# Attention experts sorted by rank, the four rarest computed in two pairs of 64 gathered rows each

**Profiler page.** One profiled execution on the slowest core, in us unless ns is written; L12 is line 12 of the kernel. 1 busy time (PEld: TensorE's weight loads), 2 busy tenths in 40 slices (PEclk: granted clock), 3 DMA queues, 4 the chain that ended last, 5 costly groups with the idle time before them and its releaser, 6 DMA issues.

```text
span 467.8 us, 7857 instructions
## 1 busy us (share of the span) xinstructions
PE 429.8 (92%) x2897; PEld 333.3 (71%) x2897; DVE 234.8 (50%) x676; ACT 136.0 (29%) x396; POOL 41.6 (9%) x75
## 2 busy tenths in 40 slices
PE   7999999990668989999999999999999999999996
PEld 6698746980167779797977979776878898385392
DVE  6644465459982261656576665757641551111112
ACT  2312324122110201354453544534112233122121
POOL 3000010001220010010101101021120000000000
PEclk9999999996679999999999999999999999999999
DMA  8999599921002202657696975636600099999900
GB/s 306 388 423 349 239 384 403 378 85 54 1 1 90 91 1 90 266 186 278 240 382 229 353 248 247 223 114 222 255 1 0 2 379 423 420 421 419 424 32 22
DMA packets 17761, 106.06 MB, mean 227 GB/s; under 512 B 3219, under 2 KB 5139, under 8 KB 6851
## 3 DMA queue, kind: packets, MB, share of 16 engines
q1 hardware_dynamic: 17442, 105.65, 58.1%
q10 hardware_dynamic: 288, 0.02, 0.0%
HBM read 105.40 MB, written 0.26 MB: 226 GB/s over the span
## 4 chain that ended last, share of the span: by engine, by line
PE 75%; DVE 12%; issue 6%; POOL 3%; ACT 3%; DVEq 1%; POOLq 0%
PE ps L952 12%; PE ps L940 10%; PE ps L1323 6%; PE ps L1332 6%; PE ps L1512 6%; PE ps L1364 6%; PE ps L928 3%; PE ps L963 2%; PE ps L982 2%; PE ps L1380 2%; PE ps L972 2%; PE ps L1096 2%; PE ps L1385 2%; PE ps L996 1%; PE ps L936 1%
## 5 line engine op out<-in xcount | busy, mean ns | idle before, releaser
L928 PE MATMUL ps<-ident 128*128 128x128 f32 x372 | 49.7, 290 | 2.7 <-POOL ident L555 2.7
L928 PEld LDWEIGHTS ps<-ident 128*128 128x128 f32 x372 | 47.4, 204 | 4.7 <-POOL ident L555 2.7
L952 PEld LDWEIGHTS ps<-y_t,ew 128*128 128x128 f32 x352 | 39.9, 192 | 1.7 <-issue 1.7
L952 PE MATMUL ps<-y_t,ew 128*128 128x128 f32 x352 | 40.2, 275 | 0.0
L940 PE MATMUL ps<-ew,y_t 128*128 128x512 f32 x72 | 33.0, 596 | 0.0
L1332 PE MATMUL ps<-y_t,ew 128*128 128x128 f32 x256 | 32.5, 277 | 0.0
L1323 PE MATMUL ps<-y_t,ew 128*128 128x128 f32 x256 | 31.9, 278 | 0.5 <-ACT y_t L659 0.5
L1323 PEld LDWEIGHTS ps<-y_t,ew 128*128 128x128 f32 x256 | 30.2, 192 | 2.2 <-issue 1.0
L1332 PEld LDWEIGHTS ps<-y_t,ew 128*128 128x128 f32 x256 | 30.1, 192 | 1.0 <-issue 1.0
L1364 PE MATMUL ps<-ew,ctx_t 128*128 128x256 f32 x128 | 29.1, 380 | 0.0
L669 ACT ACTIVATE prob_store<-ps,nmax_s 128x128 f32<-128x128 f32 x72 | 25.3, 384 | 12.5 <-DVE nmax_s L1699 12.5
(11 more groups left out here) (449 smaller groups left out, 750.7 us busy)
## 6 DMA issues: line engine op xcount, KB each, us to landing
ew<-in_l_w SPq DMA_DIRECT2D x20, 1024.0 KB, 21.6
ew<-in_l_wqk SPq DMA_DIRECT2D x8, 2048.0 KB, 7.9
dense<-in_l_w SPq DMA_DIRECT2D x12, 1024.0 KB, 21.1
erows<-in_l_rows SPq DMA_DIRECT2D x8, 1280.0 KB, 9.3
ew<-in_l_wv SPq DMA_DIRECT2D x8, 1024.0 KB, 6.9
ew<-in_l_wo SPq DMA_DIRECT2D x8, 1024.0 KB, 6.6
ew<-in_gqa_wq SPq DMA_DIRECT2D x3, 1024.0 KB, 9.9
ew<-in_gqa_wk SPq DMA_DIRECT2D x3, 1024.0 KB, 15.5
```

Of the source, the lines that this page charges most:

```text
L928: pe.matmul(ps[:, b, 3 * P:4 * P], ident[:], ident[:], start=True, stop=True)
L952: last = pe.matmul(ps[:, b, m * n:(m + 1) * n], w[:, c, (first + m) * P:(first + m + 1) * P], in_t[:, c, 0:n], start=(c == 0), stop=(c == ...
```

**Old kernel.**

| | us |
|---|---|
| median of 3 runs | 469.52 (468.16 to 469.57) |
| the profiled execution | 469.56 |
| its span, first to last instruction | 467.8 |
| of it from the expert sublayer's first query matmul to its new x | 175.55 to 346.47 |

**Reference program.**

```python
scores = (x @ gate_Wk.T + gate_bk) @ expert_queries.T * D ** -0.5
probs = softmax(scores); _, idx = top_k(probs, 2)
gated = probs * one_hot(idx).sum(-2); gated = gated / (gated.sum(-1) + 1e-9)
def expert(x):                                   # one for each of the 8
    q, k, v = split(x @ Wqkv.T + bqkv)           # 8 heads of 64
    ctx = softmax(q * scale @ k.T) @ v           # all 128 rows as keys and values
    x = layernorm(x + ctx @ Wo.T + bo, g1, be1)
    h = gelu(gelu(x @ W1.T + bf1) @ W2.T + bf2)  # 512 -> 64 -> 512
    return layernorm(x + h, g2, be2)
out = einsum('ebsd,bse->bsd', experts(x), gated)
```

**Modification.** The sublayer is done in six steps, `L2_STEPS = ((0,), (1,), (2, 3), (4,), (5, 6), (7,))`: expert 0, the most frequent of the other seven, ranks 3 and 4 as a pair, rank 1, ranks 5 and 6 as a pair, rank 2. A pair's keys and values are made for all rows, one expert after the other; its queries, scores, attention, output projection and feed-forward part for 64 gathered rows of each of the two, in the two halves of the array. A pair's rows are normalised, kept, and brought back to their places in the end by two matmuls with a gated one-hot matrix. The gate, the counts and the sort come first in the sublayer, for the loads of experts 1 to 7 need the order. Loops are written out. Of the loads only expert 0 comes early; the others go into 14 slots of 1.05 MB (`ew` and `dense`), each with its own wait. POOL's tables move ahead of the sublayer.

```diff
+L2_RANKS = (None, 0, 3, 4, 1, 5, 6, 2)
+L2_LOADS = (("q", 0, 0), ("k", 0, 1), ("v", 0, 2), ("o", 0, 3),
+            ("q", 1, 4), ("k", 1, 5), ("k", 2, 6), ("q", 2, 7), ("q", 3, 12), ("k", 3, 13),
+            ("v", 1, 0), ("q", 4, 1), ("o", 1, 2), ("k", 4, 4), ("v", 2, 5), ("v", 3, 6), ("k", 5, 3), ("o", 2, 7),
...
-            load_l2_rows(1, 1)
-            load_l2(1, 1)
...
+            sp.wait_ge(*at("l2_order_ready", 1))
+            e1 = expert_at(1)
+            load_l2("q", 1, e1)
+            load_l2("k", 1, e1)
+            e2, e3 = expert_at(2), expert_at(3)
+            load_l2("k", 2, e2)
+            load_l2("q", 2, e2)
+            load_l2("q", 3, e3)
+            load_l2("k", 3, e3)
+            load_l2_small(e1, 1)
+            load_l2_rows(e1, 1)
+            sp.wait_ge(*at("l2_q_projected", 1))
+            load_l2("v", 1, e1)
+            e4 = expert_at(4)
+            sp.wait_ge(*at("l2_k_projected", 1))
+            load_l2("q", 4, e4)
...
+            sp.wait_ge(*at("l2_expert_added", 1))
+            sp.wait_ge(*at("l2_v_ready", 2))
+            load_pair_rows((e2, e3))
+            sp.wait_ge(*at("l2_o_projected", 4))
+            load_l2("k", 6, e6)
...
+            def on_halves(b, in_t, w, columns=slice(0, D), started=False):
+                for c in range(CH):
+                    for r, w_of in zip(token_half, w):
+                        last = pe.matmul(ps[r, b, 0:columns.stop - columns.start], in_t[:, c, r], w_of[:, c, columns],
+                                         start=(c == 0 and not started), stop=(c == CH - 1))
...
+                for g in range(4):
+                    for a, r in enumerate(token_half):
+                        for rows, keys in zip(token_half, (qk_t[:, CH:], k_second)):
+                            last = pe.matmul(ps[rows, 3 + a, g * P:(g + 1) * P], qk_t[r, g, rows], keys[r, g, :],
+                                             start=True, stop=True)
...
+                for rows, values in zip(token_half, (v, v_second)):
+                    for g in range(4):
+                        for a, r in enumerate(token_half):
+                            h = 2 * g + a
+                            last = pe.matmul(ps[r, b, g * P + rows.start:g * P + rows.stop], values[:, h * DH:(h + 1) * DH],
+                                             prob_t[:, 4 * a + g, rows], start=True, stop=True)
...
+                        pe.matmul(ps[:, 5 + half, 0:D // 2], gather[:, g * P:(g + 1) * P], y[:, columns], start=True, stop=False)
+                        last = on_halves(5 + half, ctx_t, [l2_w("o", p) for p in L2_STEPS[t]], columns, True)
...
+
+            def beside_pair(t):
+                first, second = L2_STEPS[t + 2]
+                step_attend(t, 7)
+                gather_rows(t + 2)
+                step_o(t)
+                expert_k(first, range(CH))
+                pair_q(t + 2)
+                x1_transposes(t)
+                expert_k(second, (0, 1))
+                step_h1(t)
+                turn_q(t + 2)
+                expert_k(second, (2, 3))
+                step_h2(t)
+                probs_t(t + 1)
+                step_v(t + 1)
+                step_scores(t + 2)
...
+            expert_q(0, range(CH))
+            expert_k(0, (0, 1))
+            pe.wait_ge(*at("l2_mask_ready", 1))
+            pe.matmul(ps[:, 5, 8:16], ones[:], mask8, start=True, stop=True)
+            pe.matmul(ps[:, 5, 16:24], upper, mask8, start=True, stop=True).then_inc(sig("l2_counted"), 1)
+            expert_k(0, (2, 3))
+            step_v(0)
+            step_scores(0)
+            expert_q(1, range(CH))
+            expert_k(1, range(CH))
+            probs_t(0)
+            step_scores(1)
+            beside_pair(0)
+            beside_dense(1)
+            beside_pair(2)
+            beside_dense(3)
+            step_attend(4, 7)
+            step_v(5, (0,))
+            step_o(4)
+            step_v(5, (1, 2, 3))
+            pe.wait_ge(*at("l2_scatter_rows_ready", 1))
+            for k in range(2):
+                pe.transpose(ps[:, 1, k * P:(k + 1) * P], scatter_rows[:, k * P:(k + 1) * P], ident[:])
+            pe.transpose(ps[0:E, 1, 2 * P:3 * P], gated[:], ident[:]).then_inc(sig("l2_gates_turned"), 1)
+            x1_transposes(4)
+            probs_t(5)
+            step_h1(4)
+            step_h2(4)
+            step_attend(5, 0)
+            keep_clock(1, times=2)
+            step_o(5)
+            pe.wait_ge(*at("l2_scatter_ready", 1))
+            pe.matmul(bank(2), gated_t[:], be2[:], start=True, stop=False)
+            pe.matmul(bank(2), scatter[:, 0:P], pair_rows[0], start=False, stop=False)
+            keep_clock(1, times=6)
+            pe.wait_ge(*at("l2_expert_added", 5))
+            pe.matmul(bank(2), scatter[:, P:2 * P], pair_rows[1], start=False, stop=True).then_inc(sig("l2_mixed"), 1)
+            x1_transposes(5)
...
+            maxima("l2_scored", "l2_max_ready", 0, DH ** -0.5)
+            e1, e2, e3, e4, e5, e6, e7 = (expert_at(p) for p in range(1, E))
+            normalise("l2_exps_ready", "l2_prob_ready", 0)
...
+            def pair_h2_bias(t):
+                dve.wait_ge(*at("l2_h2_projected", t + 1))
+                dve.tensor_tensor(h2[:], bank(7), bf2_rows, ALU.add).then_inc(sig(f"l2_h2_biased{L2_PAIRS[t]}"), 1)
```

More of the change, by code:

```diff
@@ L136, in loads_until @@
 def loads_until(n, slot):
-    return sum(slot in slots for step in LSTM_SLOTS[:n + 1] for slots in step)
+    return L2_SLOT_LOADS[slot] + sum(slot in slots for step in LSTM_SLOTS[:n + 1] for slots in step)
 STEP_BASE = {}
@@ L470, in _, with expert_at @@
[L470 to L475, removed]
+            sp.wait_ge(*at("exph_v_projected", 1))
+            sp.wait_ge(*at("l2_order_ready", 1))
+            def expert_at(p):
+                return sp.value_load(l2_order[0:1, L2_RANKS[p]:L2_RANKS[p] + 1], min_val=0, max_val=E - 1)
@@ new lines, in gather_rows, with pair_q @@
+            def gather_rows(t):
+                g = L2_PAIRS[t]
+                pe.wait_ge(*at("l2_gather_ready", 1))
+                for c in range(CH):
+                    last = pe.matmul(ps[:, 0, c * P:(c + 1) * P], y[:, c * P:(c + 1) * P], gather[:, g * P:(g + 1) * P],
+                                     start=True, stop=True)
+                last.then_inc(sig(f"l2_gathered{g}"), 1)
+            def pair_q(t):
+                for p in L2_STEPS[t]:
+                    l2_landed("q", p)
+                pe.wait_ge(*at(f"l2_gathered_t{L2_PAIRS[t]}", 1))
+                on_halves(0, z_t, [l2_w("q", p) for p in L2_STEPS[t]]).then_inc(sig("l2_q_projected"), 1)
@@ new lines, in step_o @@
+            def step_o(t):
+                pe.wait_ge(*at("l2_ctx_t_ready", t + 1))
+                for p in L2_STEPS[t]:
+                    l2_landed("o", p)
+                for half in range(2):
+                    columns = slice(half * D // 2, (half + 1) * D // 2)
+                    if t in L2_PAIRS:
+                        g = L2_PAIRS[t]
+                        pe.matmul(ps[:, 5 + half, 0:D // 2], gather[:, g * P:(g + 1) * P], y[:, columns], start=True, stop=False)
+                        last = on_halves(5 + half, ctx_t, [l2_w("o", p) for p in L2_STEPS[t]], columns, True)
+                    else:
+                        for c in range(CH):
+                            last = pe.matmul(ps[:, 5 + half, 0:D // 2], ctx_t[:, c, :], l2_w("o", L2_STEPS[t][0])[:, c, columns],
+                                             start=(c == 0), stop=(c == CH - 1))
@@ L1405, in _ @@
-            pe.wait_ge(*at("l2_wqk_landed0", 16))
-            expert_q(0, range(CH))
-            expert_k(0, range(CH))
+                    if t in L2_PAIRS:
+                        for a, r in enumerate(token_half):
+                            last = pe.matmul(ps[r, 7, 0:DH], ew1[:, a, c, :], x1_t[:, c, r], start=(c == 0), stop=(c == CH - 1))
+                    else:
+                        last = pe.matmul(ps[0:F2, 7, 0:P], ew1[:, t % 2, c, :], x1_t[:, c, :], start=(c == 0), stop=(c == CH - 1))
```

719 lines of the change are left out of this document (451 added, 268 removed), and 2 rows, old and new, of the table L2_LOADS.

**Effect.** The kernel now needs 3.4% less time.

Before, 468.85 us (median of 4, 468.16 to 469.57); after, 454.10 us (median of 4, 450.55 to 454.85). The ratio is 0.9662, with a 95% interval of 0.9627 to 0.9697: faster by 3.4%, 0.5 us from the forecast and inside its range. The profiled execution took 453.44 us, 16.1 less than the one profiled before.

The account below looks back on a forecast made before the run. PE, busy throughout the expert sublayer's loop bodies, was taken to bound the kernel. Bodies -18.6, tail +3.1 and head +0.5 us sum to -15.0, so 469.56 becomes 454.6 us; range 449.9 to 463.6.

Parts of the forecast that it names:

- Halves: Pair's queries and output projection on two array halves: 3.51 us for 2 x 3.57; 4.38 us where one expert took 3.46.
- the rival that each half pays for its weights: Weight loads not overlapped: each of 96 half records of queries and output projections pays 137 ns; 468 us, chance 0.04.
- Small tiles: A pair's scores and attention, 32 records each: 1.94 and 1.70 us, 0.85 and 0.68 more than one expert.
- the third rival: Small tiles of a pair run side by side: 450 us; chance 0.05, shared with less at head and tail.
- The 1 us that DVE's chain was to leave uncovered: Behind a pair's second feed-forward matmul: DVE and ACT work covered by 0.4 us, uncovered 1 us if small tiles are fast.
- Bodies: Four bodies between first attentions, 99.78 us, replace six of the expert sublayer, 118.38 us: -18.6 us.
- Loads: Weight and row loads up to the first pair's attention: 20.2 MB in 57.5 us, late below 351 GB/s.
- the second rival: Loads come late: in part, near 459 and up to 464 us, chance 0.13; throughout, 473 us, chance 0.08.
- Head: Sublayer start to first attention: a load wait of 0.3 us and late probabilities; attention at 199.3 instead of 198.8, +0.5 us.
- DVE's register reads: In the head, seven reads before normalising, 4.3 us: second half of the probabilities late by some 0.2 us.
- Tail: Last pair's step 15.1 us instead of 12.76, +2.4; gelu bias, context copy and norm behind it +0.7: +3.1 us.
- the scatter matmuls stand where dummy matmuls stood: 0: At the sublayer's end: matmuls returning pair rows to their places take the place of dummy matmuls, costing nothing.

**Why the prediction was right, step by step.**

- **Halves** (queries 3.51, O 4.38 and two returns): right. 3.58 measured, and 4.82 with a return of 0.20 behind it against 4.38 + 0.60; and the rival that each half pays for its weights is out: what the records cost depends on the neighbour, not on the load. The Trainium skill's rule in TensorE: Matmul & The Clock Gate, Part 3: Packing small matmuls (a weight load overlaps only where row groups differ) does not agree with the trace: column halves share theirs, and 8 records each of two halves took 3.58 us. The same section of the Trainium skill says that matmuls start and end in program order; in the order of one half behind the other they did not, at 208.70 us.
- **Small tiles** (1.94 and 1.70): the term that was mis-sized most. Scores 1.04, attention 1.15. I took the price of the weight loads as nearest; the right end was the lower bound, one expert's price, since all four tiles run at once. That is 0.9 and 0.55 us for each pair, 2.9 in all, and the third rival in its mechanism. The 1 us that DVE's chain was to leave uncovered in that case did not come: PE idles 0.10 us in the third body.
- **Bodies**: 25.62, 23.17, 27.82, 23.17 forecast; 24.70, 25.10, 26.38, 23.16 measured. The first and third are short by the small tiles, the third also by the first feed-forward matmuls (0.61, where 1.02 was taken as the least); the second is long by the stall, without which it is 23.2. 99.34 against 99.78.
- **Loads**: the second rival, in small. The row loads landed at 247.31, and the forecast wanted them at 246.5; 1.9 us of stall, not 4 or 12. The forecast's 20.2 MB came between 189.3 and 247.3 us, which is 348 GB/s against the 351 named as deciding. But the queue moved 369 in that time, above 351, and PE waited all the same: some 1.2 MB were later loads that went beside the slow rows, so the queue's mean rate does not decide alone. The lower rate was put down to smaller pieces; it was the half of the partitions. That the weights come at 400 GB/s and over, as the last sublayer's rows said, held: 416, 393 and 420 in the windows from 186 to 224 us.
- **Head** (+0.5): it was -0.2. The order and the first load came as forecast (first landing 189.3, a wait of 0.2), but DVE's register reads, said to make the probabilities late, delayed nothing that shows. That holds at a granted clock of 1.00; where it was 0.83 ahead of the first weights, the head was 24.6 to 24.7 us, 1.4 more than before, and the forecast has no term for that.
- **Tail** (+3.1): last pair's step 14.11, not 15.1 (attention 0.6 and first feed-forward 0.4 less); behind it, by the timelines, 18.03 in place of 16.53 (329.94 to 346.47 before), +1.5 and not +0.7. The step that failed is "the scatter matmuls stand where dummy matmuls stood: 0": the second one stood behind six that had been left, 1.2 us on the chain. Without them it is +0.3.

By sum: head -0.7 against the forecast, bodies -0.4, last pair's step -1.0, last step +0.8: -1.3, and unrounded -1.4 (gate to x is 16.4 us shorter, where 15.0 was forecast). The sublayer begins 0.3 us later than before, within the 173.9 to 175.9 us of the executions profiled: 454.6 - 1.4 + 0.3 = 453.5, against 453.44 measured. The errors were of 1 to 2 us and of both signs; that the total agrees to 0.5 us is luck in good part, as they cancel.

**What to carry over.**

Half-array matmuls are worth their name only when neighbouring calls use different parts of the array, so alternate experts call by call and keep full-array work out of the middle. Load into half of the partitions only where nothing waits soon, count such transfers and what is queued with them at half the rate, and give what is wanted first a semaphore of its own. Where filler matmuls are there to hold the clock, look whether real work stands behind them.

**What was not expected of the hardware.**

- Records for a free half of the array began while three records of the busy half, earlier in the program, still waited: after the fifth of eight, both for 512 columns (208.70 against 209.12 us) and for the small tiles (223.68 against 223.78 us).
- Four 64x64 tiles ran at once: 32 records in 1.04 us, 1.52 with two at a time, 2.49 with one.
- 1.31 MB into half of the partitions held back the next load by 10.9 us, into all of them by 3.4. The DMA engines showed a share of 1.02 in both cases, at 212 and at 402 GB/s.
